# First two pairs of q and k and all of v by whole float32 matmuls in a transformer block

**Profile.** How to read it: one execution, slowest core, us unless ns; L and a number is a source line. 1 busy time by engine, 2 the same in 40 slices (tenths; PEclk the granted TensorE clock), 3 DMA queues, 4 the chain that set the end, 5 groups by cost and what they waited for, 6 DMA issues and landing times.

```text
span 62.4 us, 1225 instructions; the slowest of 8 cores (60.1 to 62.4 us)
## 1 busy us (share of the span) xinstructions
PE 54.4 (87%) x394; PEld 41.9 (67%) x394; DVE 42.7 (68%) x166; ACT 36.7 (59%) x117; POOL 30.4 (49%) x46
## 2 busy tenths in 40 slices
PE   0993697999999999999999899399999999699920
PEld 0991584949678777878777567266666778589910
DVE  0051837748858998955999999998777786835530
ACT  4303039770969989868665945487688969344200
POOL 5904206369728579555556619459627310023030
PEclk9999999999999999999999999999999999999999
DMA  0667999940000000000000000000000000000011
GB/s 0 117 97 191 231 353 320 346 154 0 0 0 0 0 0 16 0 5 0 0 0 0 0 10 0 0 0 0 0 0 0 0 10 0 0 0 0 5 37 42
DMA packets 1429, 3.02 MB, mean 48 GB/s; under 512 B 144, under 2 KB 912, under 8 KB 1424
## 3 DMA queue, kind: packets, MB, share of 16 engines
q1 hardware_dynamic: 1424, 2.96, 16.6%
HBM read 2.83 MB, written 0.13 MB: 47 GB/s over the span
## 4 chain that ended last, share of the span: by engine, by line
PE 59%; DVE 17%; DMA 11%; issue 4%; ACT 1%; SPq 1%; POOLq 1%; POOL 1%; DVEq 0%
DMA w_sb<-w_qkv 11%; PE bank L722 10%; PE bank L754 9%; PE bank L740 8%; PE bank L775 7%; PE bank L694 6%; DVE tern L543 4%; DVE clipped L538 3%; PE bank L695 3%; PE bank L696 3%; DVE probs L472 2%; DVE rounded L533 2%; PE bank L704 2%; PE bank L705 2%; PE bank L706 2%
## 5 line engine op out<-in xcount | busy, mean ns | idle before, releaser
L290 POOL TENSOR_TENSOR probs<-probs,inv_total 128x512 f32<-128x512 f32 (+1 forms) x15 | 12.7, 847 | 13.4 <-DVE inv_total L479 13.4
L378 ACT ACTIVATE probs<-probs,neg_max 128x256 f32<-128x256 f32 (+1 forms) x32 | 14.6, 457 | 3.2 <-DVE neg_max L472 3.2
L472 DVE CUSTOM_DVE_ANT_0 probs<-bank,mask 128x256 f32<-128x256 f32 (+1 forms) x32 | 10.1, 352 | 3.0 <-PE bank L722 2.8
L386 ACT COPY probsT<-bank 128x256 f32<-128x256 f32 x24 | 8.0, 371 | 4.0 <-PE bank L740 3.9
L754 PE MATMUL bank<-probsT,v_sb 128*64 128x128 f32 x96 | 8.6, 288 | 0.0
L740 PE MATMUL bank<-ident,probs 128*128 128x128 f32 x48 | 8.4, 287 | 0.0
L775 PE MATMUL bank<-wo_sb,outT 128*128 128x128 f32 x32 | 7.0, 307 | 1.0 <-DVE outT L499 1.0
L740 PEld LDWEIGHTS bank<-ident,probs 128*128 128x128 f32 x48 | 5.2, 142 | 2.2 <-issue 1.9
L775 PEld LDWEIGHTS bank<-wo_sb,outT 128*128 128x128 f32 x32 | 4.8, 189 | 2.5 <-DVE outT L499 1.4
L296 POOL TENSOR_TENSOR qk_whole<-qk_hi,qk_lo 128x256 f32<-128x256 f32 x8 | 6.5, 814 | 0.0
L366 ACT CAST qk_hi<-bank 128x512 fp32r<-128x512 f32 x7 | 4.1, 587 | 3.8 <-PE bank L696 3.6
(11 more groups left out here) (102 smaller groups left out, 108.8 us busy)
## 6 DMA issues: line engine op xcount, KB each, us to landing
w_sb<-w_qkv SPq DMA_DIRECT2D x1, 768.0 KB, 8.9
w_sb<-w_qkv SPq DMA_DIRECT2D x1, 576.0 KB, 7.0
wo_sb<-w_out SPq DMA_DIRECT2D x1, 512.0 KB, 10.1
wf_sb<-w_ffn SPq DMA_DIRECT2D x1, 512.0 KB, 10.9
w_sb<-w_qkv SPq DMA_DIRECT2D x1, 192.0 KB, 4.4
x_sb<-x SPq DMA_DIRECT2D x1, 128.0 KB, 2.8
out<-y SPq DMA_DIRECT2D x2, 64.0 KB, 1.6
col_sb<-columns SPq DMA_DIRECT2D x1, 71.0 KB, 9.1
```

Of the source, the lines that this page charges most:

```text
L290: nc.gpsimd.tensor_tensor(p_, p_, inv_total[:, s].unsqueeze(2).to_broadcast([P, 2, keys(s)]), ALU.mult).then_inc(probs_ready, 1)
L378: nc.scalar.activation(p_, p_, ACT.Exp, bias=neg_max[:, s, h:h + 1], scale=-1.0, accum_out=total[:, s, h:h + 1]).then_inc(exp_done, 1)
L386: nc.scalar.copy(probsT[:, s, cols], ps_T[s][:, cols]).then_inc(probsT_ready, 1)
L472: nc.vector.tensor_tensor_reduce(out=probs[:, s, h, 0:k], in0=ps_score[s][h][:, 0:k], in1=mask[:, 2 * P - k:], scale=1.0, scalar=MASKED, o ...
```

**Timings so far.**

| | before |
|---|---|
| median of 3 runs | 64.05 us (63.6 to 64.23) |
| the profiled execution: span of its slowest core, core 0 | 62.4 us |
| spans of cores 0 to 7 | 62.4, 60.6, 61.3, 60.9, 61.9, 60.1, 60.8, 61.6 us |
| TensorE matmul busy | 54.4 us (87%) |
| VectorE busy | 42.7 us (68%) |
| ScalarE busy | 36.7 us (59%) |
| GpSimd busy | 30.4 us (49%) |

**Task.**

```python
x = x + attention(layernorm(x), w_qkv, w_out)      # causal, logits / sqrt(64), float32
x = x + ffn(layernorm(x))                          # ternary w1, exact gelu, norm, ternary w2
# attention: qkv = einsum('bse,ehd->bshd', x, w_qkv); q, k, v = split(qkv, 3, -1)
#            logits = q @ k.T / 8, masked; softmax; @ v; einsum with w_out
```

**Patch.** Pairs 0 and 1 of q and k, and all of v, are projected by one float32 matmul each from the unsplit weights and an unsplit copy of xT. Only q and k of pairs 2 to 7 are still split. The high part of xT is made by ScalarE in one instruction from the copy in SBUF, its low part by VectorE in one. The weights arrive as pairs 0 and 1, 2 and 3, 4 to 7. The factor -1/8, which was in the split weights of q, is now the scale of the instruction that masks the scores and takes their maximum, and the fill of the mask changes sign.

```diff
-    W_PIECES = ((0, 1), (1, 4), (4, 8))
+    W_PIECES = ((0, 2), (2, 4), (4, 8))
+    WHOLE_PAIRS = 2
...
         # GpSimd
-            k_low(0)
             k_low(1)
-            v_low(1)
             k_low(2)
...
         # ScalarE
+            def xT_high():
+                act.wait_ge(xT_whole, QT)
+                nc.scalar.copy(xT_hi[:], xT[:]).then_inc(xT_half, 1)
             def w_high(n):
                 a, z = W_PIECES[n]
                 act.wait_ge(w_loaded[n], 16)
-                for c, factor in enumerate((-(D ** -0.5), 1.0)):
-                    nc.scalar.activation(w_hi[:, a:z, c], w_sb[:, a:z, c], ACT.Copy, scale=factor).then_inc(qk_w_hi, 1)
+                nc.scalar.copy(w_hi[:, a:z], w_sb[:, a:z, 0:2]).then_inc(qk_w_hi, 1)
...
-            w_high(0)
+            xT_high()
+            qk_high(0)
             w_high(1)
-            v_high(0)
-            qk_high(0)
-            v_high(1)
             qk_high(1)
             w_high(2)
...
         # VectorE
-            q_low(0)
...
-                nc.vector.tensor_copy(xT_hi[:, j * P:(j + 1) * P], ps_xT[j]).then_inc(xT_half, 1)
-            for j in range(QT):
-                dve.wait_ge(xT_half, j + 1)
-                nc.vector.tensor_tensor(xT_lo[:, j * P:(j + 1) * P], ps_xT[j], xT_hi[...].bitcast(F32), ALU.subtract)...
-            q_low(1)
+                nc.vector.tensor_copy(xT[:, j * P:(j + 1) * P], ps_xT[j]).then_inc(xT_whole, 1)
+            dve.wait_ge(xT_half, 1)
+            nc.vector.tensor_tensor(xT_lo[:], xT[:], xT_hi[:].bitcast(F32), ALU.subtract).then_inc(xT_ready, 1)
...
-            v_low(0)
             qk_low(0)
+            q_low(1)
             qk_low(1)
...
-                                   in1=mask[:, 2 * P - k:], scale=1.0, scalar=MASKED,
+                                   in1=mask[:, 2 * P - k:], scale=-(D ** -0.5), scalar=MASKED,
...
         # TensorE
-            def project_first_qk():
...
+            def project_whole_qk(p):
+                pe.wait_ge(xT_whole, QT)
+                pe.wait_ge(w_loaded[0], 16)
+                for c, ps in enumerate((ps_q[p], ps_k[p])):
+                    nc.tensor.matmul(ps, w_sb[:, p, c], xT[:], start=True, stop=True).then_inc(qk_made, 1)
...
             def project_v(j):
                 kt, half = V_STEPS[j]
-                pe.wait_ge(v_w_lo, half + 1)
+                pe.wait_ge(w_loaded[half + 1], 16)
...
-                nc.tensor.matmul(ps_v[j][:], xT_hi[:, rows], w_hi[:, pairs, 2], start=True, stop=False)
-                nc.tensor.matmul(ps_v[j][:], xT_lo[:, rows], w_hi[:, pairs, 2], start=False, stop=False)
-                nc.tensor.matmul(ps_v[j][:], xT_hi[:, rows], w_lo[:, pairs, 2], start=False, stop=True).then_inc(v_made, 1)
+                nc.tensor.matmul(ps_v[j][:], xT[:, rows], w_sb[:, pairs, 2], start=True, stop=True).then_inc(v_made, 1)
...
-            project_first_qk()
-            project_qk(1)
+            for p in range(WHOLE_PAIRS):
+                project_whole_qk(p)
             project_v(0)
```

More of the change, by code:

```diff
@@ L78, in build_block @@
         xn = sb("xn", [P, QT, E])
+        xT = sb("xT", [P, S])
         xT_hi = sb("xT_hi", [P, S], F32R)
@@ L81, in build_block @@
         w_sb = sb("w_sb", [P, PAIRS, 3, PD])
-        w_hi = sb("w_hi", [P, PAIRS, 3, PD], F32R)
-        w_lo = sb("w_lo", [P, PAIRS, 3, PD], F32R)
+        w_hi = sb("w_hi", [P, PAIRS, 2, PD], F32R)
+        w_lo = sb("w_lo", [P, PAIRS, 2, PD], F32R)
         wo_sb = sb("wo_sb", [P, PAIRS, E])
@@ L163, in build_block @@
         xT_made = sem("xT_made")
+        xT_whole = sem("xT_whole")
         xT_half = sem("xT_half")
@@ L166, in build_block @@
         qk_w_hi = sem("qk_w_hi")
-        v_w_hi = sem("v_w_hi")
         q_w_lo = sem("q_w_lo")
         k_w_lo = sem("k_w_lo")
-        v_w_lo = sem("v_w_lo")
         h_gain_ready = sem("h_gain_ready")
@@ L263, in _ @@
             pool.wait_ge(zeroed, 2)
-            nc.gpsimd.affine_select(out=mask[:, P:], in_=mask[:, P:], compare_op=ALU.is_ge, fill=MASKED,
+            nc.gpsimd.affine_select(out=mask[:, P:], in_=mask[:, P:], compare_op=ALU.is_ge, fill=-MASKED,
                                     base=0, pattern=[[-1, P]], channel_multiplier=1).then_inc(consts, 1)
@@ L273, in k_low @@
                 a, z = W_PIECES[n]
-                pool.wait_ge(qk_w_hi, 2 * n + 2)
+                pool.wait_ge(qk_w_hi, n)
                 nc.gpsimd.tensor_tensor(w_lo[:, a:z, 1], w_sb[:, a:z, 1], w_hi[:, a:z, 1].bitcast(F32),
                                         ALU.subtract).then_inc(k_w_lo, 1)
[L278 to L284, removed]
             def normalise(s):
@@ L434, in q_low @@
                 a, z = W_PIECES[n]
[L435 to L438, removed]
-            q_low(0)
+                dve.wait_ge(qk_w_hi, n)
+                nc.vector.tensor_tensor(w_lo[:, a:z, 0], w_sb[:, a:z, 0], w_hi[:, a:z, 0].bitcast(F32),
+                                        ALU.subtract).then_inc(q_w_lo, 1)
             dve.wait_ge(ln1_pow, 1)
@@ L446, in _ @@
                 dve.wait_ge(xT_made, j + 1)
-                nc.vector.tensor_copy(xT_hi[:, j * P:(j + 1) * P], ps_xT[j]).then_inc(xT_half, 1)
-            for j in range(QT):
-                dve.wait_ge(xT_half, j + 1)
-                nc.vector.tensor_tensor(xT_lo[:, j * P:(j + 1) * P], ps_xT[j], xT_hi[:, j * P:(j + 1) * P].bitcast(F32),
-                                        ALU.subtract).then_inc(xT_ready, 1)
-            q_low(1)
+                nc.vector.tensor_copy(xT[:, j * P:(j + 1) * P], ps_xT[j]).then_inc(xT_whole, 1)
+            dve.wait_ge(xT_half, 1)
+            nc.vector.tensor_tensor(xT_lo[:], xT[:], xT_hi[:].bitcast(F32), ALU.subtract).then_inc(xT_ready, 1)
             def qk_low(p):
@@ L499, in out_copy @@
                 nc.vector.tensor_copy(outT[:, s], ps_out[s]).then_inc(outT_ready, 1)
[L501 to L506, removed]
             def weight_sum(n):
@@ L675, in _ @@
         def _(pe):
-            def project_first_qk():
[L678 to L686, removed]
+            def project_whole_qk(p):
[3 more added lines that the diff above has]
+                    nc.tensor.matmul(ps, w_sb[:, p, c], xT[:], start=True, stop=True).then_inc(qk_made, 1)
             def project_qk(p):
                 piece = [p < z for a, z in W_PIECES].index(True)
-                if p >= 2:
-                    pe.wait_ge(qk_ready, p)
+                pe.wait_ge(xT_ready, 1)
+                pe.wait_ge(qk_ready, p)
                 for c, (ps, w_lo_ready) in enumerate(((ps_q[p], q_w_lo), (ps_k[p], k_w_lo))):
-                    pe.wait_ge(w_lo_ready, piece + 1)
+                    pe.wait_ge(w_lo_ready, piece)
                     nc.tensor.matmul(ps, w_hi[:, p, c], xT_hi[:], start=True, stop=False)
```

**Effect.** Run time went up by 2.5%.

| | before | after |
|---|---|---|
| median | 63.83 us (63.43 to 64.23, 4 runs) | 65.44 us (65.34 to 65.56, 4 runs) |
| ratio, 95% interval | | 1.0248 [1.0185, 1.0312] |
| longest span in the profiled execution | 62.4 us | 63.2 us |

A forecast was written before the change was run, and what follows sets the result against it. TensorE's pace on the slowest core was taken to bound the opening: step 0 shorter by 1.15 us, three later value projections longer by 0.45, net -0.7 carried to the end, giving 63.3 us, range 62.4 to 64.6.

The forecast's parts named there:

- TensorE sets the end in the opening stretch, and its pace decides: First projection to step 1's scores: TensorE nearly without pause on core 0, at half pace until 16.57 us.
- At full pace a whole float32 matmul takes 0.43 us with 256 columns and 0.85 with 512: Opening projections: one whole float32 matmul replaces three float32r ones; at 512 columns 0.85 us against 0.70.
- Nothing is gained up to step 0, which starts at 13.1: Projections before step 0: from 7.95 us, four matmuls of 0.85 and one of 1.71 end at 13.1, as before.
- Without the pause for the split weights, 0.41 us on core 0, full pace comes some 3 us sooner: Wait for pair 1's split weights: without it TensorE is busy from about 7.95; slowest core's full pace some 3 us sooner.
- Full pace comes sooner, so step 0 lasts 2.47 us instead of 3.62, and this is carried to the end: Step 0 on the slowest core: -1.15 us; three later value projections +0.45; net -0.7 kept to the end.
- The strongest way to slower: the pace rises only at 16.6, 64.8 us: Value projections: second costs 0.43 us, two more 0.15 each, +0.75 in all; chance of slower 0.17.
- the forecast gain: Whole kernel: net -0.7 us, to 63.3 us; chance of over 1% faster 0.50.

The follow-up runs named there:

- the changed kernel with late pace: Changed kernel, x normalised only once weights of pairs 0 and 1 landed, loads of w_out, w_ffn and columns issued after step 1's scores: 64.34 us, ratio 1.0066.

**Why the prediction was wrong.**

The forecast was 63.3 us, a gain of 0.7; the kernel took 65.44, 1.6 us more than before. The main cause is a granted TensorE clock of 0.81 on four of the eight cores, from 11 us to the end. With it cores end at 62.4 to 63.4 us, without it, in the same executions, at 57.7 to 59.9; the slowest core sets the time. What brought it is the early start of TensorE that came with the change, together with the loads that moved at the same time, as far as the runs below show. Of the loss of 1.6 us, about 1.4 is the longest span (about 61.9 in a typical execution before, 63.2 to 63.4 after); about 0.3 lies outside all spans, where the time is 1.8 to 1.9 us longer than the longest span before and 2.1 to 2.2 after. Why that grew is open; it is not the low clock, as the changed kernel with its normalisation held back, without that clock, has 2.1 to 2.2 too.

- *TensorE sets the end in the opening stretch, and its pace decides.* Right, and more so than I said. On the cores left at the full clock the spans are 57.7 to 59.9 us, against 60.1 to 62.4 in the profiled execution before.
- *At full pace a whole float32 matmul takes 0.43 us with 256 columns and 0.85 with 512.* Right: the value projection (512) took 0.86 us, and the four q and k matmuls 1.8 us to the start of the next, against four times 0.43.
- *Nothing is gained up to step 0, which starts at 13.1.* Wrong, on the good side: it starts at 9.4 to 11.2 us. I kept the transposes where they were. I had not seen that the normalisation stood in VectorE's program behind the low part of q's weights and waited for a load with it. When that goes, TensorE's pause before the transposes on core 0 shrinks from 1.61 to 0.78 us, and six cores have full pace (2.4 GHz) from 5 to 7 us on.
- *Without the pause for the split weights, 0.41 us on core 0, full pace comes some 3 us sooner.* It came 6 to 11 us sooner on six cores, by the early start. With the normalisation of x held back until the first weights had landed, it came at 10.3 to 13.4 us on seven cores, against 12.6 to 16.6 before: about the 3 us. But the reason was not shown, and the trace before speaks against it: core 6 paused longer than core 0 at the same place, and had full pace at 13.3 us, not 16.6. So that agreement may be luck.

```profile
9.48 0.58 PE L694 MATMUL bank<-xT_hi,w_hi 128*128 128x256 f32 x1 [0.71 <-DVE w_lo L436]
```

- *Full pace comes sooner, so step 0 lasts 2.47 us instead of 3.62, and this is carried to the end.* This is the step that failed. The pace did come, and step 0 took 2.41 us on core 0. But I took the full clock, once reached, as kept. On four cores it was cut to 0.81 towards the end of step 0, for 51 us and more, to the end. Of two cores with the same early pace, core 3 at the full clock ended at 57.8 us and core 5 at 63.2: 5.4 us, of which 0.3 was there when step 0 began.
- *The strongest way to slower: the pace rises only at 16.6, 64.8 us.* It was not that: the pace rose earlier than I thought.

What the runs show: with the normalisation held back until the first weights had landed, and nothing else altered, the low clock was gone (none in the profiled execution, and no core's mean under 0.96 in four) and the kernel took 64.23 us. So neither the whole float32 matmuls nor the moved factor brings it by itself. Nor did the forecast gain come there, with the clock kept: the time is 1.3% over the kernel before. Its transposes start at 6.1 to 7.4 us instead of 5.9 to 7.0, and its slowest core, 62.0 us, is the one that got full pace last, at 13.4. The kernel before, made to start early and with its pause filled by split matmuls, was granted 0.81 on four cores for 8 to 10 us, so whole float32 is not needed for it.

The traffic takes part. With the loads of w_out and w_ffn issued after the scores of step 1, the changed kernel took 62.87 us, 1.3% under the kernel before: the clock stayed at 1.00 while the queues were quiet and fell only after the loads had begun, for 5 to 15 us. Late traffic by itself is harmless: in the kernel before, the same wait brought no low clock (63.75 us), nor did it in the changed kernel with late pace (64.34 us).

So in every trace taken here the low clock came only with both, an early full pace on six or more of the eight cores and DMA traffic beside or just before it. It need not be the early cores that are cut: with the later loads two cores that reached full pace only after 10 us were, and two early ones were not. That traffic takes part is seen within single traces; that early pace is needed is seen best on one chip, where the kernel before shows no mean clock under 0.94 in 19 executions, and the same kernel with the early start and the filled pause was cut. The changed kernels with late pace ran on other chips than the changed kernels that showed the low clock beside them, so there a difference between chips is not excluded. Nor is it excluded that the low clock can come without early pace: one of 58 executions of the kernel before, without a trace, took 67.51 us with mean clocks of 0.79 to 0.88 on seven cores. What stays open besides is why pace that comes late is safe, when all eight cores are just as busy at full pace from 16.6 us on, and why the low clock lasted to the end in the change and 5 to 15 us in the variants. That early pace without traffic is safe all through rests on one execution of 60.45 us (w_out and w_ffn constant) and on the quiet stretches of the kernel with later loads.

**What to carry to other kernels.**

When a change makes TensorE denser at the start on all cores, ask what clock it will be granted, not only what it will do at the clock it has now: compare the granted clocks and spans of all cores before reading any instruction. Read each engine's program in order for instructions that wait for something their successors don't need; taking one away can move more than the change itself. Loads that are not wanted until later need not be issued at the beginning: one wait turned 65.44 us into 62.87 here, 2.5% over the kernel before into 1.3% under it.

**What the runs showed of the hardware that was not expected.**

- The clock of 0.81 comes and goes by pairs of cores (0 and 1, 2 and 3, 4 and 5, 6 and 7), within 0.3 us. With the loads of w_out and w_ffn issued after step 1's scores, cores 0 and 1 had it for 15.1 us, 4 and 5 for 5.3, 6 and 7 for 6.5, and 2 and 3 not at all.
- A core can lose the full pace in a short pause: in the kernel before with its normalisation first, after 1.97 us without a matmul, the granted clock was 0.50 for 6.8 us on core 0, and the kernel took 63.83 us, as without the early start.
- Two fills by GpSimd, of 0.95 us each, beside VectorE's normalisation stretched that from 0.60 to 1.90 us and delayed TensorE by 2 us. The Trainium skill, on the page "SBUF — State Buffer", section "Terms", says that these two engines share a pair of ports of which one holds the lock for a whole instruction; the trace agrees, as the normalisation, begun at 5.72 us, ended at 7.62, after the second fill at 7.47.
